# The row that one-hot comparisons read, in PSUM instead of SBUF

**Profiler page.** The page is one execution under the profiler, slowest core; times in us unless marked ns, Lnnn a source line. Parts: engine busy times, 40 slices in busy tenths (PEclk is TensorE's granted clock), DMA queues, the critical chain, the costliest instruction groups (busy, mean ns, idle before and its releaser), DMA issues.

```text
span 12854.3 us, 138414 instructions
## 1 busy us (share of the span) xinstructions
PE 7050.3 (55%) x26735; PEld 5559.8 (43%) x26735; DVE 5492.7 (43%) x13723; ACT 1285.2 (10%) x4110; POOL 9654.6 (75%) x9989
## 2 busy tenths in 40 slices
PE   5444444444444533333333333347777777777777
PEld 4444444444444533333333333335555555555555
DVE  6555555555555333333333333343333333333332
ACT  1000000000000000000000000011111111111111
POOL 5777777777777677777777777767777777777777
PEclk5555555555555555555555555555555555555555
DMA  3333333333333333333333333343333333333333
GB/s 112 88 88 88 89 88 88 88 89 88 88 88 89 105 92 92 92 92 92 92 92 92 92 92 92 92 106 87 87 86 86 87 86 87 86 86 86 87 86 93
DMA packets 980878, 1162.54 MB, mean 90 GB/s; under 512 B 504975, under 2 KB 752753, under 8 KB 980603
## 3 DMA queue, kind: packets, MB, share of 16 engines
q0 software_dynamic: 319200, 490.93, 19.9%
q1 hardware_dynamic: 661546, 671.36, 15.5%
q10 hardware_dynamic: 112, 0.04, 0.0%
HBM read 651.86 MB, written 509.46 MB: 90 GB/s over the span
## 4 chain that ended last, share of the span: by engine, by line
POOL 44%; issue 33%; DMA 12%; DVE 11%; POOLq 1%; PE 0%; DVEq 0%; ACT 0%; ACTq 0%; SPq 0%
POOL rows_ring L453 42%; DMA rows_ring<-table,src_ring 11%; DVE state_ring L979 7%; DVE rows_ring L964 3%; POOL agg L488 2%; POOLq L263 1%; DVE act_t L858 0%; PE bank L543 0%; DVEq L963 0%; PE bank L518 0%; DMA agg<-running,row_ring 0%; DMA resid<-in_x 0%; POOLq L451 0%; DMA fix_vals<-running,fix_row 0%; DMA running<-fix_vals,fix_row 0%
## 5 line engine op out<-in xcount | busy, mean ns | idle before, releaser
L453 POOL DMA_INDIRECT rows_ring<-table,src_ring x9675 | 9337.0, 965 | 3046.2 <-issue 2792.6
L598 PE MATMUL bank<-w_edge_sb,attr_ring 32*128 32x96 f32 x12900 | 3150.6, 427 | 2460.6 <-DMA attr_ring<-in_ea 2459.5
L964 DVE TENSOR_TENSOR rows_ring<-bank,rows_ring 128x480 f32<-128x480 f32 x1935 | 1272.4, 658 | 6556.3 <-DMA rows_ring<-table,src_ring 6533.8
L598 PEld LDWEIGHTS bank<-w_edge_sb,attr_ring 32*128 32x128 f32 x12900 | 2842.9, 324 | 2703.4 <-issue 2612.7
L979 DVE SCALAR_TENSOR_TENSOR state_ring<-state_ring,keep_ring,rows_ring 128x96 f32<-128x96 f32 x9675 | 3113.6, 322 | 445.3 <-DVE rows_ring L964 126.5
L616 PE MATMUL bank<-attr_ring,w_h_sb 18*96 18x512 f32 x1290 | 1297.7, 1107 | 929.6 <-DMA attr_ring<-in_ea 927.4
L606 PE MATMUL bank<-lo_hot,hi_hot 128*98 128x128 bf16 x3225 | 496.6, 319 | 2181.7 <-DVE hi_hot L958 2181.7
L629 PE MATMUL bank<-w_e_sb,hid_ring 97*128 97x96 f32 x6450 | 1579.4, 432 | 0.0
L629 PEld LDWEIGHTS bank<-w_e_sb,hid_ring 97*128 97x128 f32 x6450 | 1423.8, 329 | 178.7 <-issue 178.7
L606 PEld LDWEIGHTS bank<-lo_hot,hi_hot 128*98 128x98 bf16 x3225 | 360.5, 194 | 2337.3 <-DVE hi_hot L958 2337.1
L761 ACT ACTIVATE keep_ring<-keep_mul,far_below 128x5 f32 (+1 forms) x1290 | 385.7, 299 | 7788.5 <-DVE state_ring L979 7788.0
(11 more groups left out here) (101 smaller groups left out, 1077.5 us busy)
## 6 DMA issues: line engine op xcount, KB each, us to landing
running<-state_ring SPq DMA_DIRECT2D x1935, 240.0 KB, 2.0
rows_ring<-table,src_ring POOLq DMA_INDIRECT x9675, 2.6
attr_ring<-in_ea SPq DMA_DIRECT2D x1290, 80.0 KB, 2.2
src_ring<-in_src SPq DMA_DIRECT2D x1935, 2.5 KB, 1.7
attr_ring<-in_ea SPq DMA_DIRECT2D x645, 45.0 KB
feat_dram<-feat_t SPq DMA_DIRECT2D x42, 336.0 KB, 3.7
prev_t<-feat_dram SPq DMA_DIRECT2D x42, 336.0 KB, 3.5
table<-store SPq DMA_DIRECT2D x28, 336.0 KB, 2.4
```

Source lines behind the costliest of these rows:

```text
L453: pool.indirect_dma_start(rows_ring[:, r, c, :], None, table[k][:, :], bass.IndirectOffsetOnAxis(ap=src_ring[:, r, c:c + 1], axis=0),).the ...
L598: last = nc.tensor.matmul(term[r][:, c * D:c * D + D], attr_ring[0:DE0, r, c * P:c * P + P], w[:, :], start=True, stop=True)
L964: v.tensor_tensor(flat(rows_ring[:, r]), term[r][:, 0:BD], flat(rows_ring[:, r]), join).then_inc(combined[k], 1)
```

**Old kernel.**

- median of three runs: 12864.31 us (12861.16 to 12875.03)
- span of the profiled execution, first to last instruction: 12854.3 us
- TensorE matmul busy: 7050.3 us (55%)
- TensorE weight load busy: 5559.8 us (43%)
- VectorE busy: 5492.7 us (43%)
- ScalarE busy: 1285.2 us (10%)
- GpSimd busy: 9654.6 us (75%)
- the chain that ended last, by engine: GpSimd 44%, issue 33%, DMA 12%, VectorE 11%
- first layer's comparisons, first and last start: 97.5 us and 4305.8 us

**Computes.**

```python
def _egnn_conv(x, src, dst, edge_attr, W_msg, W_edge, W_root, b):
    msg = x[src] @ W_msg + edge_attr @ W_edge
    agg = jax.ops.segment_max(msg, dst, num_segments=x.shape[0])
    agg = jnp.where(jnp.isneginf(agg), 0.0, agg)
    return agg + x @ W_root + b
...
h = jnp.maximum(_layernorm(x, axis=-1), 0.0)
c1 = leaky_relu(_egnn_conv(h,  src, dst, edge_attr_32, W1_msg, W1_edge, W1_root, b1))
c2 = leaky_relu(_egnn_conv(c1, src, dst, edge_attr_32, W2_msg, W2_edge, W2_root, b2))
x = x + c2
# third layer: the messages are multiplied by a small network of edge_attr_17 and summed by segment
```

**Patch.** The row of numbers `iota_b`, a bf16 tile in SBUF, becomes `iota_ps`, the first 128 columns of an f32 bank of PSUM. The copy that fills it is now followed by a wait of VectorE for its own completion. Both comparisons read the row from there; their first operand and their output stay in SBUF, in bf16. The bank is used otherwise only after the first layer's edge loop.

```diff
-        iota_b = sb("iota_b", [P, P], BF16)
...
         count_ps = bank[7]
+        iota_ps = bank[6]
...
-                v.tensor_copy(iota_b[:, :], iota_i[:, :])
+                step(v.tensor_copy(iota_ps[:, 0:P], iota_i[:, :]))
...
                             v.tensor_tensor(lo_hot[:, r], digit_ring[:, r, 0, :, None].to_broadcast([P, SB, P]),
-                                            iota_b[:, None, :].to_broadcast([P, SB, P]), ALU.is_equal)
+                                            iota_ps[:, None, 0:P].to_broadcast([P, SB, P]), ALU.is_equal)
                             v.tensor_tensor(hi_hot[:, r], digit_ring[:, r, 1, :, None].to_broadcast([P, SB, HI]),
-                                            iota_b[:, None, 0:HI].to_broadcast([P, SB, HI]), ALU.is_equal
+                                            iota_ps[:, None, 0:HI].to_broadcast([P, SB, HI]), ALU.is_equal
                                             ).then_inc(s_hot, 1)
```

**Outcome.** The kernel now needs 1.4% less time.

The changed kernel takes 12693.20 us (median of four runs, 12690.48 to 12695.14), the kernel before 12868.87 us (median of four runs, the three on its page above and one more). The ratio is 0.9863, with a 95% interval of 0.9849 to 0.9877: 1.4% faster, 175.7 us by the medians. The two profiled executions span 12854.3 and 12688.7 us, 165.6 us apart.

What follows compares the result with a forecast made beforehand. The prediction took GpSimd's gathers to bound the edge loops. Saving 0.052 us on each of 3225 first-layer gathers gives 168 us at most; less a little kept by the scan, it took off 164 us: 12700 us, range 12680 to 12780.

Steps and rivals of the forecast that it cites:

- GpSimd's gathers set the pace; VectorE waits: Edge loops: GpSimd issues gathers one after another, one per 1.304 us in the first layer; VectorE waits for what they land.
- The excess lies inside the gather instruction: First layer's edge loop: a gather is busy 1000 ns against the second layer's 948, with the same issue time, about 0.305 us.
- A gather is held until the comparison ends: First layer: a gather begun inside the second comparison took 1.34 us instead of 0.94, seemingly held until the comparison ended.
- One operand in PSUM is enough: First layer's comparisons: with one PSUM operand, like the join, whose gather took 0.94 us, they should stop holding gathers.
- The rival, that the PSUM operand wouldn't free GpSimd: First layer: comparisons at half their rate double the hold, adding 168 us, to 13030 us; slower by over 0.2%: chance 0.04.
- The comparisons would cost the same: First layer, VectorE: join takes 658 ns for 480 elements, second comparison 660 for 490; 992 us idle would hide slightly dearer ones.
- The scan keeps a little: VectorE's scan still reads two SBUF operands; its remaining hold is small, by the second layer's 948 ns against an undisturbed 944.
- 168 us at most: First layer's largest possible gain: 0.052 us times 3225 gathers; the prediction took off 164 us.

**Why the prediction was right, and where its sum was loose.**

It said 12700 us, from 12680 to 12780; 12693.2 was measured. The main cause of the measured outcome: in the first layer's edge loop, which runs at the pace of GpSimd's gathers, a VectorE comparison with both operands in SBUF kept every gather that started inside it (none did in its first 0.1 us) from going on until the comparison ended, and with one operand in PSUM it keeps none. A gather that nothing holds takes 944 ns; what the first layer's gathers took beyond that sums to 181.0 us before and 15.6 us after, 165.4 us less, and the profiled spans are 165.6 us apart.

- **GpSimd's gathers set the pace; VectorE waits.** Right. With the comparisons done twice per batch, the row in PSUM, VectorE had 1.47 us more per batch, and the kernel took 12697.94 us, where the changed one took 12693.2.
- **The excess lies inside the gather instruction.** Right: a first-layer gather went from a mean of 1000 ns to 949, the issue time of 0.305 us stayed, and the second layer's gathers stayed at 948.
- **A gather is held until the comparison ends.** Inferred from one pair of records, and borne out: 606 of the 606 gathers counted inside a comparison were held and ended 817 ns after its end, by the median. The Trainium skill, "SBUF — State Buffer", section "Who interferes with whom", has the rule: a VectorE instruction with two SBUF inputs contends with a GpSimd instruction that reads SBUF, since its second input comes through the read interface that the two engines share. By the Trainium skill, section "SBUF: two separate sides" of that page, whichever starts first has the shared ports for its whole instruction and the other waits. For a held gather the trace agrees, with those 817 ns. Where the gather came first it does not: a step of VectorE's scan then grew from 319 ns to 388 at most, and did not wait for the gather's whole 944. In the first of these two sections the Trainium skill also tells of a probe in which such a VectorE instruction (`tensor_tensor`) did not stall a DMA. Here 606 gathers, which are DMAs issued by GpSimd, were held by one, and the measurement decides.
- **One operand in PSUM is enough.** Right, but the row it was read from couldn't show it. The prediction argued from a gather that began 0.05 us inside the join, which has one operand in PSUM, and wasn't held. So early a start is not held by two SBUF operands either: 258 gathers began in the first 95 ns of a scan step, which reads two, and none was held. Better evidence came later. With the comparisons done twice from SBUF, 180 gathers began 100 to 215 ns into the join, where a scan step or a comparison holds, and none was held. The rival, that the PSUM operand wouldn't free GpSimd, fell with the result. The change altered the type along with the place; the row's type has no part in it. With the row as f32 in SBUF the kernel took 12925.28 us beside 12924.33 before. With the row left in SBUF and the digits in PSUM it took 12697.94. So it is the number of SBUF operands, not the row and not its type.
- **The comparisons would cost the same.** Right: 816 ns where it was 825, and 657 where it was 660.
- **The scan keeps a little.** Right: it still reads two SBUF operands, and the 15.6 us that are left are its holds. Its steps take 0.32 us, and it holds only gathers that start about 0.1 to 0.2 us into one: of earlier ones none was held, and those with under 0.12 us of the step left weren't either.
- **"168 us at most" was no bound.** This is the one step that failed. The prediction took the 52 ns by which a first-layer gather was longer than one of the second layer, times the layer's 3225 gathers, for the most that could be won. The medians differ by 175.7 us, and in the series of the experiments by 226 (12924.33 for the kernel before against 12697.94 with the digits in PSUM). The 52 ns per gather came from one execution. What a hold costs is the time that is left of the comparison when the gather starts, and that hangs on how the two engines happen to fall against each other. A batch is five gathers. One of them is held in the kernel before, for 256 ns, and one with the row as f32 in SBUF, for 346, since there twice as many gathers started in the first, longer comparison (293 against 145). Over 645 batches that is 58 us. That the kernel before took 55 us more in the series of the experiments for this reason is likely, since the f32 row timed the same there, but no trace of the kernel before was taken in that series.

It isn't shown which access of the gather is held; no run took the gather apart. The traces show that its beginning is exposed: an unheld gather needs 944 ns, a held one 817 ns from the end of the comparison. If it goes on at that end, about 127 ns lie ahead of the point where it waits; that is an estimate from these two numbers.

**What to carry to other kernels.**

Where GpSimd's indirect DMAs set the pace, look for VectorE instructions that read two SBUF operands while they are issued, and put one operand, a constant row say, into PSUM; which of the two didn't matter here (12693 us with the row there, 12698 with the digits). Look for the cost in the mean of the gather, compared with a stage that lacks the instruction, and in the gathers that start more than 0.1 us inside it, as the scan here held none that started earlier; the median (944 ns here) and VectorE's busy share don't show it. Don't scale such a cost with the number of instructions: a held gather moves the next one's start, and here twice the comparisons cost nothing more.

**What the runs showed of the hardware that was not expected.**

- Doubling the comparisons, with both operands in SBUF, gave 12911.48 us beside 12924.33 for one pair. Two gathers per batch were held instead of one, but the second for only 66 ns on average, since a release sets when the next gather starts.
- The kernels without holds by the comparisons agree closely, 12693.2 and twice 12697.94 us, while the kernel before moved from 12868.87 to 12924.33 us between the two series. That fits a time that hangs on how two engines fall against each other, but why they fell otherwise in the second series isn't shown.
- The wait goes both ways, and who comes first decides. Gathers that began in the first 95 ns of a scan step weren't held (258 in the kernel before), and the step waited instead, 367 ns by the mean where the gather began 60 to 95 ns in, against 319. VectorE isn't what bounds this loop, so that costs nothing here.
